# Graph layers: low-part one-hots kept from counting to ranking, channel sums held in PSUM, one norm split between two engines

**Profile.** How to read it: one execution, slowest core, us unless ns; L and a number is a source line. 1 busy time by engine, 2 the same in 40 slices (tenths; PEclk the granted TensorE clock), 3 DMA queues, 4 the chain that set the end, 5 groups by cost and what they waited for, 6 DMA issues and landing times. The chain is left out here.

```text
span 5982.1 us, 87960 instructions
## 1 busy us (share of the span) xinstructions
PE 4661.5 (78%) x20762; PEld 3053.5 (51%) x20762; DVE 4691.2 (78%) x11177; ACT 2829.8 (47%) x5609; POOL 3472.0 (58%) x3345
## 2 busy tenths in 40 slices
PE   7899969999879978568755777577776688998665
PEld 2355534444478867447654322233333576776555
DVE  8999946666657744894476999699988578998998
ACT  0588823333357733123201777467666233333777
POOL 0477747777700067767676666577776677775000
PEclk9899979999989989659977888799887899999777
DMA  7332345555579967767676888666654576776998
GB/s 307 78 49 49 48 117 158 154 146 153 153 285 364 360 194 218 200 205 216 196 225 206 309 306 307 220 166 167 162 153 133 172 221 215 229 229 216 335 337 296
DMA packets 608830, 1234.41 MB, mean 206 GB/s; under 512 B 178196, under 2 KB 400294, under 8 KB 608708
## 3 DMA queue, kind: packets, MB, share of 16 engines
q1 hardware_dynamic: 263284, 480.55, 28.5%
q10 hardware_dynamic: 191856, 439.37, 19.3%
q0 software_dynamic: 153568, 313.14, 18.9%
HBM read 813.28 MB, written 492.25 MB: 218 GB/s over the span
## 5 line engine op out<-in xcount | busy, mean ns | idle before, releaser
L1503 POOL DMA_INDIRECT node_g<-sums,node_idx x782 | 812.2, 1039 | 328.0 <-issue 215.4
L918 DVE TENSOR_TENSOR_SCAN hyp_acc<-hyp_keep,hyp_acc,hyp_turn 128x512 f32<-128x512 bf16 x392 | 480.0, 1266 | 381.4 <-PE hyp_turn L874 377.6
L855 POOL DMA_INDIRECT hyp_rows<-sums,hyp_meta x588 | 591.2, 1005 | 247.5 <-issue 167.0
L874 PE MATMUL hyp_turn<-ident,hyp_rows 128*128 128x128 f32 x1568 | 278.7, 336 | 303.8 <-DMA hyp_rows<-sums,hyp_meta 243.5
L855 POOL DMA_INDIRECT hyp_rows<-nodes,hyp_meta x196 | 197.2, 1006 | 522.5 <-DMA hyp_keep<-keep_dst 465.8
L874 PEld LDWEIGHTS hyp_turn<-ident,hyp_rows 128*128 128x128 f32 x1568 | 224.3, 173 | 367.7 <-DMA hyp_rows<-sums,hyp_meta 247.1
L887 PE MATMUL hyp_row<-w_W,hyp_acc 128*128 128x256 f32 x1568 | 361.3, 385 | 0.0
L594 POOL DMA_INDIRECT records_dst<-rec,rank x196 | 194.7, 993 | 277.2 <-ACT rank L524 221.4
L1535 PE MATMUL node_y<-w_Ws,node_x_T 128*128 128x256 f32 x1564 | 349.9, 381 | 0.3 <-DVE node_res L1662 0.3
L1535 PE MATMUL node_y<-wT_W_root,node_x_T 128*128 128x256 f32 x1564 | 349.4, 380 | 0.0
L994 ACT ACTIVATE hyp_res<-hyp_row,hyp_meta 128x256 f32<-128x256 f32 x392 | 164.3, 470 | 390.7 <-PE hyp_row L887 390.7
(11 more groups left out here) (419 smaller groups left out, 13737.7 us busy)
## 6 DMA issues: line engine op xcount, KB each, us to landing
sums<-hyp_res ACTq DMA_DIRECT2D x196, 512.0 KB
nodes<-node_res ACTq DMA_DIRECT2D x130, 768.0 KB
node_x<-nodes SPq DMA_DIRECT2D x130, 768.0 KB
att_spread<-expo SPq DMA_DIRECT2D x392, 128.0 KB
gat_spread<-expo SPq DMA_DIRECT2D x196, 256.0 KB, 5.0
delta<-fill_rows ACTq DMA_DIRECT2D x65, 768.0 KB
node_x<-in_x_dram SPq DMA_DIRECT2D x65, 768.0 KB
node_g<-delta SPq DMA_DIRECT2D x65, 768.0 KB
```

The source lines that it names most:

```text
L855: pool.indirect_dma_start(out=rows[u][:, t, :], out_offset=None, in_=table, in_offset=bass.IndirectOffsetOnAxis(ap=meta[u][:, IDX + t:IDX ...
L874: ins = pe.transpose(turn_ps[u % WB][:, h, t * P:(t + 1) * P], rows[u][:, t, h * P:(h + 1) * P], k.ident[:])
L918: dve.tensor_tensor_scan(acc[u][:, h, :], keep[u][:], turn_ps[u % WB][:, h, :], acc[(u - 1) % SL][:, h, CH - 1:CH], ALU.mult, ALU.add).the ...
L1503: pool.indirect_dma_start(out=g_in[u][0:parts, j, :], out_offset=None, in_=sums, in_offset=bass.IndirectOffsetOnAxis(ap=idx[u][0:parts, j: ...
```

**Starting point.**

| what | value |
|---|---|
| time, median of 3 runs | 5989.81 us (5989.5 to 5995.42) |
| the profiled execution's own time | 5983.93 us |
| its span | 5982.1 us |
| busy: TensorE / VectorE / ScalarE / GpSimd | 78% / 78% / 47% / 58% |
| DMA over the span | 218 GB/s |

**Reference program.**

```python
x = _layernorm(x + L0_attention(x, edge_index))     # softmax over the edges of a node, plus x @ Ws
x = _layernorm(x + L1_hypergraph(x, edge_index))    # two hypergraph convolutions, then _prelu(h, a)
x = _layernorm(x + L2_gat(x, edge_index))
x = _layernorm(x + L3_graphconv(x, edge_weight, edge_index))

# L3: a batch norm over all nodes, so it needs the sum and the sum of squares of each channel
out = agg @ W_rel.T + b_rel + x @ W_root.T
mean = out.mean(axis=0)
var = out.var(axis=0)
out = (out - mean) * jax.lax.rsqrt(var + EPS) * gamma + beta
out = jax.nn.relu(jax.nn.relu(out) + x)
```

**Patch.** It has four parts. (1) The low-part one-hots of all 196 tiles are kept in one tile, `one_lo`, in the counting loop and read again by the ranking loop. VectorE makes those of `dst`, ScalarE those of `src`, as Relu(1 - |iota - key|). (2) The prefill of `delta` is issued by SyncE inside the ranking loop, one store of 768 KB to every second tile. (3) In the "root" pass VectorE adds rows and squares pairwise into two PSUM banks, where two reductions of 1536 elements to 256 and a matmul for each group were before, and ScalarE prefills `g_in` in the place of VectorE. (4) In the "hyper" pass ScalarE does two of the six tiles of the second norm.

```diff
 # counting loop
+                    def distance(t, u):
+                        act.activation(off[u][:], iota_lo[:], ACT.Abs, scale=-1.0,
+                                       bias=k.cols["src_lo"][:, bass.ds(t, 1)]).then_inc(far.sem, 1)
+                    def tile(t, u, turn):
+                        distance(t + 1, (u + 1) % SLOTS)
+                        act.wait_ge(far.sem, far.at(t))
+                        act.activation(one_lo[:, bass.ds(t, 1), 1, :].rearrange("p a l -> p (a l)"), off[u][:], ACT.Relu,
+                                       scale=-1.0, bias=ones[:, 0:1]).then_inc(bent.sem, 1)
...
                     def tile(t, u, turn):
                         dve.wait_ge(used.sem, used.at(t - SLOTS))
+                        dve.tensor_scalar(one_lo[:, bass.ds(t, 1), 0, :].rearrange("p a l -> p (a l)"), iota_lo[:],
+                                          k.cols["dst_lo"][:, bass.ds(t, 1)], None, ALU.is_equal)
                         for f in KEYS:
                             dve.tensor_scalar(one_hi[u][f][:], iota_hi[:], k.cols[f + "_hi"][:, bass.ds(t, 1)], None,
-                                              ALU.is_equal)
-                            dve.tensor_scalar(one_lo[u][f][:], iota_lo[:], k.cols[f + "_lo"][:, bass.ds(t, 1)], None,
                                               ALU.is_equal).then_inc(made.sem, 1)
 # ranking loop
+                    def tile_and_fill(t, u, turn):
+                        tile(t, u, turn)
+                        if u % 2:
+                            fill(turn * 2 + u // 2)
...
                         for f in KEYS:
                             dve.tensor_scalar(one_hi[s][f][:], iota_hi[:], k.cols[f + "_hi"][:, bass.ds(t, 1)], None,
-                                              ALU.is_equal)
-                            dve.tensor_scalar(one_lo[s][f][:], iota_lo[:], k.cols[f + "_lo"][:, bass.ds(t, 1)], None,
                                               ALU.is_equal).then_inc(made.sem, 1)
 # node_pass
+    BY_ACT = 2
...
+                def norm_again_rest(g, u, turn, parts, tiles):
+                    act.wait_ge(related.sem, related.at(g))
+                    act.wait_ge(kept.sem, kept.at(g))
...
+                    for j in range(G - BY_ACT, G):
+                        ins = act.activation(twice[u][0:parts, j, :], res[u][0:parts, j, :], ACT.Copy,
+                                             scale=ratio[u][0:parts, j:j + 1])
+                    ins.then_inc(shared.sem, 1)
...
-                    pipeline(act, SL, (AHEAD, partial(fill, engine=act)), (-1, norm_rows), (0, root), (1, bend),
-                             (-2, store_again))
+                    pipeline(act, SL, (AHEAD, partial(fill, engine=act)), (-1, norm_rows),
+                             (-1, norm_again_rest), (0, root), (1, bend), (-2, store_again))
                 else:
-                    pipeline(act, SL, (1, copy_turned), (0, square))
+                    pipeline(act, SL, (AHEAD, partial(fill, engine=act)), (1, copy_turned), (0, square))
...
-                    dve.tensor_reduce(part[u % 2][0:parts, 0, :], res[u][at].rearrange("p j f -> p f j"),
-                                      mybir.AxisListType.X, ALU.add)
...
+                    dve.tensor_tensor(sum_ps[at], res[u][0:parts, 2 * n:2 * n + w, :].rearrange("p j f -> p (j f)"), sum_ps[at],
+                                      ALU.add).then_inc(row_summed.sem, 1)
...
+                    dve.tensor_tensor(sq_ps[at], half[u % 2][0:parts, 2 * n:2 * n + w, :].rearrange("p j f -> p (j f)"), sq_ps[at],
+                                      ALU.add).then_inc(sq_summed.sem, 1)
...
-                    pipeline(dve, SL, (AHEAD, partial(fill, engine=dve)), (-1, add_up_squares), (0, add), (0, add_up_rows))
+                    pipeline(dve, SL, (0, add), *((offset, partial(work, n=n)) for n in range(PAIRS)
+                                                  for offset, work in ((-1, add_up_squares), (0, add_up_rows))))
```

More of the change, by code:

```diff
@@ L250, in sort_edges @@
         one_hi = [{f: sb(f"one_hi{u}_{f}", [P, HI], FP16) for f in KEYS} for u in range(SLOTS)]
-        one_lo = [{f: sb(f"one_lo{u}_{f}", [P, P], FP16) for f in KEYS} for u in range(SLOTS)]
+        one_lo = sb("one_lo", [P, NT, 2, P], FP16)
+        off = [sb(f"off{u}", [P, P], FP16) for u in range(SLOTS)]
         with ExitStack() as st:
@@ L256, in sort_edges @@
             made = Tally(nc, "count_made", 2)
+            far = Tally(nc, "count_far")
+            bent = Tally(nc, "count_bent")
             used = Tally(nc, "count_used", 2, lead=SLOTS)
@@ L259, in sort_edges, with _ @@
             with nc.Block() as block:
+                @block.sync
+                def _(sp):
+                    for j in range(G):
+                        sp.dma_start(fill_rows[:, j, :], fill_with.partition_broadcast(P)).then_inc(s_fill_in, 16)
+                    sp.wait_ge(s_fill_in, 16 * G)
                 @block.scalar
                 def _(act):
[L262 to L269, removed]
+                    def distance(t, u):
[6 more added lines that the diff above has]
+                                       scale=-1.0, bias=ones[:, 0:1]).then_inc(bent.sem, 1)
+                    distance(0, 0)
+                    rounds(act, NT - 1, SLOTS, tile)
+                    t, u = NT - 1, (NT - 1) % SLOTS
+                    act.wait_ge(far.sem, far.at(t))
+                    act.activation(one_lo[:, t, 1, :], off[u][:], ACT.Relu, scale=-1.0, bias=ones[:, 0:1]
+                                   ).then_inc(bent.sem, 1)
                 @block.vector
@@ L293, in tile @@
                             pe.wait_ge(made.sem, made.at(t, n + 1))
-                            pe.matmul(hist[f][:, 0:HI], one_lo[u][f][:], one_hi[u][f][:], start=False, stop=False
-                                      ).then_inc(used.sem, 1)
+                            if n == 1:
+                                pe.wait_ge(bent.sem, bent.at(t))
+                            pe.matmul(hist[f][:, 0:HI], one_lo[:, bass.ds(t, 1), n, :].rearrange("p a l -> p (a l)"),
+                                      one_hi[u][f][:], start=False, stop=False).then_inc(used.sem, 1)
                     rounds(pe, NT, SLOTS, tile)
@@ L435, in tile, with fill @@
                                          ).then_inc(row_in[u].sem, 16)
-                    rounds(sp, NT, SLOTS, tile)
+                    def fill(g, parts=P, tiles=G):
+                        sp.dma_start(node_rows(filled_table, g, parts, tiles), fill_rows[0:parts, 0:tiles, :]
+                                     ).then_inc(s_filled, 16)
+                    def tile_and_fill(t, u, turn):
+                        tile(t, u, turn)
+                        if u % 2:
+                            fill(turn * 2 + u // 2)
+                    FILLING = 2 * NG // SLOTS * SLOTS
+                    rounds(sp, FILLING, SLOTS, tile_and_fill)
+                    for g in range(FILLING // 2, NG):
+                        fill(g)
+                    fill(NG, TAIL, 1)
+                    rounds(sp, NT - FILLING, SLOTS, lambda t, u, turn: tile(t + FILLING, u, turn))
                     sp.wait_ge(s_filled, 16 * (NG + 1))
@@ L548, in turn_tile @@
                         pe.wait_ge(copied.sem, copied.at(t - 1))
-                        for n, f in enumerate(KEYS):
-                            pe.wait_ge(made.sem, made.at(t, n + 1))
-                            ins = pe.transpose(turn_16[:, n * P:(n + 1) * P], one_lo[u % SLOTS][f][:], ident_16[:])
+                        for n in range(2):
+                            ins = pe.transpose(turn_16[:, n * P:(n + 1) * P],
+                                               one_lo[:, bass.ds(t, 1), n, :].rearrange("p a l -> p (a l)"), ident_16[:])
                         ins.then_inc(turned.sem, 1)
@@ L566, in look_up @@
                                 pe.matmul(at_ps[f][:, 0:HI], at, table[u % 2][f][:], start=False, stop=True)
-                            pe.matmul(count_ps[f][:, 0:HI], one_lo[s][f][:], one_hi[s][f][:], start=(v == 0), stop=True,
-                                      skip_group_check=True).then_inc(counted.sem, 1)
+                            pe.wait_ge(made.sem, made.at(t, n + 1))
+                            pe.matmul(count_ps[f][:, 0:HI], one_lo[:, bass.ds(t, 1), n, :].rearrange("p a l -> p (a l)"),
+                                      one_hi[s][f][:], start=(v == 0), stop=True, skip_group_check=True
+                                      ).then_inc(counted.sem, 1)
                         for n, f in enumerate(KEYS):
@@ L1427, in node_pass @@
             std, rstd = [t[:, 0, :] for t in stds], [t[:, 0, :] for t in rstds]
-        part, one_col, zero_col = sb("part", [P, 2, C], slots=2), sb1("one_col", [P, 1]), sb1("zero_col", [P, 1])
+        if not norm:
+            one_col, totals, first = sb1("one_col", [P, 1]), sb("totals", [P, 2 * C], slots=2), sb1("first", [1, 2, C])
```

(99 more changed lines are left out.)

**Estimate beforehand.** Four barrier-separated stages, paced by VectorE (counting, "hyper") or GpSimd (ranking, "root"), so gains add: 31 + 18 + 26 + 36 = 111 us off 5990, some lost to new waits. Predicted 5885 us, range 5850 to 5930.

**After the run.** The kernel now needs 1.6% less time.

The changed kernel takes 5893.81 us (5891.91 to 5900.23, 4 runs) against 5989.66 us (4 runs): ratio 0.984, 95% interval 0.9823 to 0.9857, or 96 us less. The profiled execution took 5891.91 us, its span 5890.2 us.

A forecast was written before the change was run, and what follows sets the result against it.

The forecast's parts named there:

- some loss: Whole kernel: some of the summed 111 us gain will be lost to new waits; no separate size given.
- one term of 18 us: Ranking loop: VectorE loses both low one-hots, GpSimd has no room at 2.6 us per tile; about 18 us less.
- Counting loop, said 31 us: Counting loop: VectorE alone sets the pace; one 0.16 us low one-hot per tile goes to ScalarE, 196 tiles, 31 us less.
- "Root" pass, said 26 us by the prefill and nothing by the reductions: "Root" pass: GpSimd's gathers limit; the prefill copy on ScalarE cuts the group from 8.26 to 7.86 us, 26 us less.
- "Hyper" pass, said 36 us: "Hyper" pass: VectorE paces at 8.7 us per group; two products to ScalarE make it 8.1, 65 x 0.55 = 36 us less.
- the bubble of each block of 12 tiles: Ranking loop: GpSimd's wait for ranks at each block, the only part VectorE getting ahead can absorb; about 18 us.
- That the prefill hides in the ranking loop: Ranking loop: the prefill's DMA joins a loop that moved 57 GB/s and should hide.
- The strongest way to the other side: Stores delay ranking 0.4 us per tile (78 us), late ScalarE takes "hyper" gain: 6011 us; slower in all 0.03.

The follow-up runs named there:

- The fixed slots: Changed kernel, TensorE reading ranking's low one-hots from four fixed-address slots filled by SyncE's DMA: 5895.64 us; with all prefill stores in the counting loop too, 5874.32 us.

**Why the prediction was right, with one term that failed.**

The forecast was 5885 us, in a range of 5850 to 5930, as 111 us off less some loss; measured were 5893.81 us, 96 us off. Stage by stage the 111 us came to 86.6, as one term of 18 us gave nothing; the total lies nearer because some 5 us between the two profiled executions fell in stretches where executions differ by as much anyway. That part of the match is luck. The main cause of the outcome: three of the four changed stages were paced by VectorE's work or by what VectorE did to GpSimd, and gave 27.3, 30.6 and 28.9 us.

- **Counting loop, said 31 us, measured 27.3.** The claim was that VectorE alone sets the pace and that a low one-hot holds it 0.16 us. The tile fell from 0.79 to 0.65 us, 0.14 less. With that one-hot given back to VectorE the loop took 153.9 us again, as before, even with the prefill stores elsewhere. So the stores that ran beside it at 413 GB/s had cost it nothing.
- **"Root" pass, said 26 us by the prefill and nothing by the reductions, measured 28.9.** The claim was that GpSimd stands right behind VectorE and that of its six gathers per group only the one that meets VectorE's copy could be shortened. With the copy given back to VectorE and all else kept, the pass took 20.7 us more, while VectorE waited for gathered rows 99.1 us in 52 groups, 1.9 us each. With the copy alone moved, in the kernel before, 24.5 us came, and the time that GpSimd spent in gathers fell by 24.6 us, from 417.8 to 393.2. In the kernel before VectorE was full as well, busy 8.24 us of a group of 8.27, so moving the copy relieved both engines; that the stretched gathers are enough by themselves is shown by the run in which VectorE had time to spare. The rewriting of the sums was worth the other 4.4 us of the pass once the copy had moved (8.2 us with the copy still on VectorE), and its final step costs 3.3 us more after it. The Trainium skill (SBUF — State Buffer, "SBUF: two separate sides") says that a two-port VectorE copy of fp32 within SBUF keeps GpSimd from writing the descriptors of its DMAs. This case agrees: a gather beside the copy took 1.41 us before and 1.33 us in the run with the copy given back; beside the additions that read a PSUM operand, or beside ScalarE's copy, it took 1.01 us.
- **"Hyper" pass, said 36 us, measured 30.6.** The claim was that VectorE paces it and that two of six products take 0.6 us off its group, counted as 0.55. The group fell from 8.71 to 8.21 us (means over the steady groups), 0.50, and with all six products on VectorE again the pass took 28.1 us more. ScalarE's slack of 1.18 us before its roots was enough, but is used up: two products of 0.91 us and a wait of 0.63 us for its own first norm stand there now.
- **Ranking loop, said 18 us, measured none (547.7 to 547.9). This step failed.** It said that GpSimd has no room, with a scatter of 1.05 us and 0.31 of issue twice per tile, and that VectorE, two one-hots lighter, would get ahead and absorb the bubble of each block of 12 tiles, the wait for new bases at its end. No working stood behind the 18 us, and twice 1.36 is 2.72, not the stated 2.6: one of the two scatters took 0.98 us, which makes the 2.64 us that a tile took. The bubble did shrink (TensorE's wait for the new bases from 36 to 28 us), but the tile inside a block became longer, 2.69 against 2.64 us. The kept one-hots sit at an address that depends on the tile number, and the trace shows two register operations of 46 ns per tile in TensorE's queue at the transposes' line, where before had none. Those transposes lie on a circle: TensorE counts, ScalarE copies the table of counts and then the transposed one-hots (lo_T), and TensorE transposes the next tile's and looks up. On it VectorE has no part inside a block. From the last lookup of one tile to the first of the next, with the transposes between them, TensorE took 0.31 us before and 0.52 after. With the one-hots at fixed addresses and no stores in the loop, a block of 12 tiles took 32.2 to 32.7 us against 33.6, and the loop 524.5 us against 543.1 with only the stores taken out. That 18.6 us is near the forecast's 18 by chance: it is no absorbed bubble but the longer circle undone, down to GpSimd's pace. That pace had itself fallen from 2.64 to 2.57 us per tile, as both scatters now took 0.98 us, so GpSimd did have some room. The other suspect, the stores of 768 KB, costs 4.8 us, little more than the 3.6 us by which two traces of one ranking code differ; most of it lies in the first block and in the two where the stores end.
- **That the prefill hides in the ranking loop** was nearly right, by those 4.8 us. The strongest way to the other side, 0.4 us per tile from the stores and a late ScalarE that takes the gain of "hyper" away, did not occur: blocks without stores took the same 33.6 us as blocks with them, and "hyper" kept its 30.6 us.

What is not settled: whether the address work itself or only its place behind the wait for the lo_T copy costs the 0.1 us per tile; no run moved it ahead of the wait. The fixed slots also changed how the data gets there. Nor is it shown why GpSimd's scatter of the src records became shorter.

**What to carry to other kernels.**

When an engine looks full, ask which other engine's instruction stretches beside its work: moving one 0.94 us copy off VectorE gave 24.5 us, while about 2 us per group less for the sums on the same engine (two reductions of 2.88 and 2.78 us, now six additions that start 0.60 us apart) gave 4.4 more. Before crediting a stage with freed time, walk the loop between the other engines; here that loop, lengthened by the change itself, set 2.69 us per tile where 2.64 had stood. A tile kept for later was not free to read here once its address was computed in the loop.

**What the runs showed of the hardware that was not expected.**

- Two transposes on TensorE took 0.12 us with fixed addresses and 0.26 us with addresses made from the loop's counter, between the starts of the first transpose and of the next lookup (medians over the loop 0.12 and 0.25).
- A prefill stream of 413 GB/s did not slow VectorE's one-hots at all: 153.9 us for the counting loop with and without it.
- Stores of 768 KB in the same queue were harmless to key rows that are loaded four tiles ahead, but delayed slot copies that could only be issued after TensorE's last use of the slot: blocks of 33.2 to 38.8 us, where 32.2 to 32.7 stood without the stores.
- GpSimd's scatter of the src records in the ranking loop took 1.03 us on average while VectorE made low one-hots in the same loop and 0.98 where it did not, over eight traces; the cause was not isolated.
